# Step slots by class of router, router exps inside the mixer's table sessions, and run 0's ups ahead of its weights' transposes

### What is the reference?

```python
def ffn(x):                                  # E=64 experts of 32, top 8; 2 shared experts of 256
    probs = softmax(x @ router_w + router_b)
    tw, ti = top_k(probs, 8); tw /= sum(tw)
    routed = sum_e cw_e * (silu(x @ w1[e] + b1[e]) @ w2[e] + b2[e])   # cw_e: tw where ti == e
    return routed + sum_s (silu(x @ sw1[s] + sb1[s]) @ sw2[s] + sb2[s])
def mixer(u):                                # 4 heads of 64, state 128
    z, xBC, dt = split(u @ W_in.T)
    x, B, C = split(silu(causal_conv4(xBC) + conv_b)); dt = softplus(dt + dt_bias)
    state = state * exp(dt * A) + dt * B x;  y = state C + D x
    return rmsnorm(y * silu(z)) * norm_w @ W_out.T
```

### What was edited?

The one router table becomes a table for each class of run: the first, those alone (1, 2 and 15), and the others by r modulo 3. The mixer's table gets other slots and an anchor one slot later. The exps of the runs of the three modular classes fall into slots of the mixer's two exp sessions and are issued there, without table loads of their own. `xn_hi` is copied from `r_xT` in SBUF, as a step with a slot of its own. In the first run `cwT` stands at slot 3, so that the ups of slots 0 to 3 are issued ahead of it. TensorE gets 12 products on constants at the start and 4 behind the first transposes.

```diff
-SSM_FIRST, SSM_EVERY = 30, 30
-RT = dict(stats=-17, moments=-17, rstd=-16, xn=-15, xnT=-13, logits=-11, peak=-11, shifted=-10, exp=-9,
-          top=-7, rest=-7, top_probs=-6, cwq=-5, cwT=-3, rows_out=0,
-          ffn_y=BLOCKS + LAG, ffn_yT=BLOCKS + LAG + 1, store=BLOCKS + LAG + 5)
+RT = dict(rows_out=0, ffn_y=23, ffn_yT=24, store=33)
+ROUTER = {
+    "first": dict(stats=-20, moments=-18, rstd=-19, xn=-15, xnT=-12, xn_hi=-11, logits=-8, peak=-7, shifted=-9,
+             exp=-7, top=-3, rest=-2, top_probs=-4, cwq=-3, cwT=3, rows_out=1),
+    "alone": dict(stats=-19, moments=-17, rstd=-17, xn=-17, xnT=-14, xn_hi=-13, logits=-11, peak=-11, shifted=-8,
+             exp=-10, top=-7, rest=-6, top_probs=-7, cwq=-5, cwT=-2),
+    0: dict(stats=-19, moments=-17, rstd=-14, xn=-16, xnT=-14, xn_hi=-6, logits=-13, peak=-13, shifted=-12, exp=-11,
+       top=-11, rest=-7, top_probs=-6, cwq=-3, cwT=-1),
+    1: dict(stats=-16, moments=-16, rstd=-15, xn=-14, xnT=-12, xn_hi=-11, logits=-11, peak=-11, shifted=-11, exp=-9,
+       top=-9, rest=-8, top_probs=-5, cwq=-4, cwT=-4),
+    2: dict(stats=-29, moments=-29, rstd=-28, xn=-28, xnT=-25, xn_hi=-11, logits=-23, peak=-23, shifted=-22,
+       exp=-21, top=-9, rest=-9, top_probs=-8, cwq=-7, cwT=-5),
+}
+WARM_UP = 12
+WARM_GAP = 4
+SSM_FIRST, SSM_EVERY = 31, 30
-Z_AT, Z_BANK = [3, 4, 8, 6], "daac"
+Z_AT, Z_BANK = [3, 4, 9, 6], "daac"
-CHAN_AT, CHAN_BANK = [7, 10, 11, 13], "dcda"
+CHAN_AT, CHAN_BANK = [6, 10, 12, 13], "dcda"
-MT = dict(stats=-5, moments=-5, rstd=-4, xn=-3, xnT=-1, xT_lo=0, neg_abs=9, exp=10, softplus=11,
-          time=11, sums=18, taps=[1, 1, 2], conv_silu=4, seg_rhs=[12, 13, 14, 15], seg=[18, 18, 18, 19],
-          decays=18, pre=20, mix=21, main=23, y=23, state_dec=21, yT=26, rms=27, out=28)
+MT = dict(stats=-6, moments=-6, rstd=-6, xn=-5, xnT=-1, xT_lo=-1, neg_abs=9, exp=10, softplus=10, time=10, sums=18,
+     taps=[1, 2, 2], conv_silu=4, seg_rhs=[12, 12, 16, 17], seg=[15, 18, 18, 19], decays=18, pre=21, mix=21,
+     main=23, y=23, state_dec=22, yT=27, rms=27, out=28)
...
+def class_of(r):
+    return "first" if r == 0 else "alone" if r in (1, 2, len(RUNS) - 1) else r % 3
+STEPS = [dict(RT, **ROUTER[class_of(r)]) for r in range(len(RUNS))]
+EXP_SLOT = [run_start(r) + STEPS[r]["exp"] for r in range(len(RUNS))]
+SESSIONS = [anchor(b) + MT[name] for b in range(BATCHES) for name in ("exp", "decays")]
...
+        if rel == STEPS[r]["xn_hi"]:
+            nc.scalar.activation(m.xn_hi[:, r % 2, :], m.r_xT[:, r % 2, :], ACT.Copy).then_inc(s["xn_hi"], 1)
-        if rel == RT["exp"]:
+        if rel == STEPS[r]["exp"] and EXP_SLOT[r] not in SESSIONS:
...
+    def session_exps(n):
+        for r in range(len(RUNS)):
+            if EXP_SLOT[r] == n:
+                router_exp(r)
...
         nc.scalar.activation(m.ln_u[:, :], m.exp_na[:, :], ACT.Ln, bias=1.0).then_inc(s["ln_u"], 1)
+        session_exps(anchor(b) + MT["exp"])
...
                              b_ps[:, 0:3 * TPB * NH], ACT.Exp).then_inc(s["b_read"], 1)
+        session_exps(anchor(b) + MT["decays"])
...
+    def keep_busy(count):
+        for _ in range(count):
+            nc.tensor.matmul(d_ps[:, 0:P], m.ones[:, :], m.ones[:, :], start=True, stop=True)
+    pe.wait_ge(s["consts"], 1)
+    keep_busy(WARM_UP)
```

More of the change, by code:

```diff
@@ L80, in anchor @@
     return SSM_FIRST + SSM_EVERY * b
+def class_of(r):
[3 more added lines that the diff above has]
+SESSIONS = [anchor(b) + MT[name] for b in range(BATCHES) for name in ("exp", "decays")]
 def runs_at(n):
-    return [(r, n - run_start(r)) for r in range(len(RUNS)) if RT["stats"] <= n - run_start(r) <= RT["store"]]
+    return [(r, n - run_start(r)) for r in range(len(RUNS)) if STEPS[r]["stats"] <= n - run_start(r) <= RT["store"]]
 def mixers_at(n):
@@ L155, in bank_uses @@
             for name in ("xnT", "logits", "cwT", "ffn_yT"):
-                if rel == RT[name]:
+                if rel == STEPS[r][name]:
                     use("b", name, r)
@@ L311, in sync_program @@
         for r, rel in runs_at(n):
-            if rel == RT["rows_out"]:
+            if rel == STEPS[r]["rows_out"]:
                 rows_out(r)
@@ L316, in sync_program @@
         for r, rel in runs_at(n):
-            if rel == RT["store"] and RUNS[r][0] == 1:
+            if rel == STEPS[r]["store"] and RUNS[r][0] == 1:
                 store(r)
@@ L372, in router @@
     def router(r, rel):
-        if rel == RT["xnT"]:
+        if rel == STEPS[r]["xnT"]:
             bank_free("b", "xnT", r)
@@ L376, in router @@
             transposed(b_ps, [m.r_xn[:, r % 2, t, :] for t in range(TPB)], s["b_ready"])
-        if rel == RT["logits"]:
+            if r == 0:
+                keep_busy(WARM_GAP)
+        if rel == STEPS[r]["logits"]:
             bank_free("b", "logits", r)
@@ L385, in router @@
             last.then_inc(s["b_ready"], 1)
-        if rel == RT["cwT"]:
+        if rel == STEPS[r]["cwT"]:
             bank_free("b", "cwT", r)
@@ L390, in router @@
                        s["b_ready"])
-        if rel == RT["ffn_yT"]:
+        if rel == STEPS[r]["ffn_yT"]:
             bank_free("b", "ffn_yT", r)
@@ L516, in router @@
     def router(r, rel):
-        if rel == RT["xnT"]:
+        if rel == STEPS[r]["xnT"]:
+            act.wait_ge(*done(s["xn_lo"], r - 2))
             act.wait_ge(*done(s["b_ready"], nth_use("b", "xnT", r)))
             nc.scalar.activation(m.r_xT[:, r % 2, :], b_ps[:, :], ACT.Copy).then_inc(s["r_xT"], 1)
-            nc.scalar.activation(m.xn_hi[:, r % 2, :], b_ps[:, :], ACT.Copy).then_inc(s["b_read"], 1)
-        if rel == RT["exp"]:
+            act.wait_ge(*done(s["r_xT"], r))
+            act.sem_inc(s["b_read"], 1)
+        if rel == STEPS[r]["xn_hi"]:
+            nc.scalar.activation(m.xn_hi[:, r % 2, :], m.r_xT[:, r % 2, :], ACT.Copy).then_inc(s["xn_hi"], 1)
+        if rel == STEPS[r]["exp"] and EXP_SLOT[r] not in SESSIONS:
             if r:
                 nc.scalar.preload_act_table(ACT.Exp)
-            act.wait_ge(*done(s["shifted"], r))
-            nc.scalar.activation(m.probs[:, r % 2, :, :], m.logits[:, r % 2, :, :], ACT.Exp
-                                 ).then_inc(s["probs"], 1)
+            router_exp(r)
             if r == 0:
@@ L535, in router @@
             act.sem_inc(s["b_read"], 1)
-        if rel == RT["ffn_y"]:
+        if rel == STEPS[r]["ffn_y"]:
             act.wait_ge(*done(s["down_done"], run_start(r) + BLOCKS - 1))
@@ L541, in router, with router_exp @@
                                  scale=0.5).then_inc(s["ffn_y"], 1)
+    def router_exp(r):
+        act.wait_ge(*done(s["shifted"], r))
+        nc.scalar.activation(m.probs[:, r % 2, :, :], m.logits[:, r % 2, :, :], ACT.Exp).then_inc(s["probs"], 1)
+    def session_exps(n):
+        for r in range(len(RUNS)):
+            if EXP_SLOT[r] == n:
+                router_exp(r)
     def softplus_exps(b):
@@ L632, in scalar_program @@
         for r, rel in runs_at(n):
-            if rel != RT["ffn_y"]:
+            if rel != STEPS[r]["ffn_y"]:
                 router(r, rel)
@@ L653, in router @@
         p = r % 2
-        if rel == RT["stats"]:
+        if rel == STEPS[r]["stats"]:
             if side:
@@ L663, in router @@
             last.then_inc(s["r_stats"], 1)
-        if rel == RT["moments"]:
+        if rel == STEPS[r]["moments"]:
             dve.wait_ge(*done(s["r_stats"], r))
@@ L668, in router @@
             last.then_inc(s["r_moments"], 1)
-        if rel == RT["xn"]:
+        if rel == STEPS[r]["xn"]:
             dve.wait_ge(*done(s["r_rstd"], r))
@@ L681, in router @@
                                     ).then_inc(s["b_read"], 1)
-        if rel == RT["peak"]:
+        if rel == STEPS[r]["peak"]:
             dve.wait_ge(*done(s["b_read"], nth_use("b", "logits", r)))
             nc.vector.tensor_reduce(m.peak[:, p, :], m.logits[:, p, :, :], AX.X, ALU.max).then_inc(s["peak"], 1)
-        if rel == RT["top"]:
+        if rel == STEPS[r]["top"]:
             dve.wait_ge(*done(s["probs"], r))
@@ L689, in router @@
             last.then_inc(s["top"], 1)
-        if rel == RT["rest"]:
+        if rel == STEPS[r]["rest"]:
             dve.wait_ge(*done(s["top"], r))
@@ L876, in router @@
         p = r % 2
-        if rel == RT["rstd"]:
+        if rel == STEPS[r]["rstd"]:
             root(m.r_var[:, p, :], m.r_moments[:, p, :, 1], m.r_rstd[:, p, :], s["r_moments"], s["r_var"],
                  s["r_rstd"], r)
-        if rel == RT["xnT"]:
-            pool.wait_ge(*done(s["r_xT"], r))
-            pool.wait_ge(*done(s["b_read"], nth_use("b", "xnT", r)))
+        if rel == STEPS[r]["xn_hi"]:
+            pool.wait_ge(*done(s["xn_hi"], r))
             nc.gpsimd.tensor_tensor(m.xn_lo[:, p, :], m.r_xT[:, p, :], m.xn_hi[:, p, :].bitcast(F32), ALU.subtract
                                     ).then_inc(s["xn_lo"], 1)
-        if rel == RT["shifted"]:
+        if rel == STEPS[r]["shifted"]:
             pool.wait_ge(*done(s["peak"], r))
@@ L889, in router @@
```

(4 more changed lines are left out.)

### Where does the old version spend its time?

How to read it: one execution, slowest core, us unless ns; L and a number is a source line. 1 busy time by engine, 2 the same in 40 slices (tenths; PEclk the granted TensorE clock), 3 DMA queues, 4 the chain that set the end, 5 groups by cost and what they waited for, 6 DMA issues and landing times.

```text
span 791.5 us, 10587 instructions
## 1 busy us (share of the span) xinstructions
PE 725.0 (92%) x2992; PEld 484.5 (61%) x2992; DVE 460.9 (58%) x1273; ACT 454.1 (57%) x761; POOL 250.1 (32%) x412
## 2 busy tenths in 40 slices
PE   1999979997999799979997999799979997999997
PEld 1655646764666477646665776476647764776663
DVE  4255475666576666656765765567557655673433
ACT  3455757566556564655674647555746475454542
POOL 4112053415331543154314431443144324431100
PEclk9999999998999899999998999899989999999999
DMA  7445433232233232322332333323323323244453
GB/s 273 106 121 125 125 77 98 74 90 86 67 94 97 61 101 80 99 87 83 96 87 67 97 92 85 87 67 94 87 66 101 94 81 99 82 105 123 116 138 103
DMA packets 53705, 77.44 MB, mean 98 GB/s; under 512 B 17808, under 2 KB 17936, under 8 KB 53264
## 3 DMA queue, kind: packets, MB, share of 16 engines
q1 hardware_dynamic: 53360, 76.49, 34.8%
q10 hardware_dynamic: 288, 0.29, 0.1%
HBM read 72.51 MB, written 4.19 MB: 97 GB/s over the span
## 4 chain that ended last, share of the span: by engine, by line
PE 56%; DVE 21%; ACT 11%; issue 4%; SPq 3%; DMA 3%; POOL 2%; DVEq 0%; POOLq 0%; ACTq 0%
PE acc_ps L366 21%; PE up_ps L352 6%; PE up_ps L353 5%; PE up_ps L354 5%; DVE hidden L648 5%; DVE gate_chan L757 4%; SPq L294 3%; PE b_ps L334 2%; ACT up_ps L512 2%; PE d_ps L486 2%; PE b_ps L383 2%; PE acc_ps L370 2%; ACT L530 1%; ACT L523 1%; DMA gates<-gate_rows 1%
## 5 line engine op out<-in xcount | busy, mean ns | idle before, releaser
L366 PE MATMUL acc_ps<-hidden,w 128*128 128x512 f32 x640 | 332.7, 606 | 0.9 <-DVE hidden L648 0.9
L648 DVE TENSOR_TENSOR hidden<-up_ps,gates 128x512 f32<-128x512 f32 x256 | 173.4, 687 | 256.9 <-ACT up_ps L512 223.5
L512 ACT ACTIVATE up_ps<-up_ps,small 128x512 f32<-128x512 f32 x256 | 168.1, 662 | 222.1 <-PE up_ps L354 221.7
L352 PE MATMUL up_ps<-xn_hi,w_hi 128*128 128x512 f32 x320 | 247.5, 773 | 13.3 <-DVE hidden L648 13.3
L353 PE MATMUL up_ps<-xn_lo,w_hi 128*128 128x512 f32 x320 | 128.5, 402 | 0.0
L354 PE MATMUL up_ps<-xn_hi,w_lo 128*128 128x512 f32 x320 | 128.1, 400 | 0.0
L366 PEld LDWEIGHTS acc_ps<-hidden,w 128*128 128x128 f32 x640 | 110.5, 192 | 23.9 <-issue 6.9
L352 PEld LDWEIGHTS up_ps<-xn_hi,w_hi 128*128 128x128 f32 x320 | 62.1, 194 | 97.3 <-issue 58.2
L353 PEld LDWEIGHTS up_ps<-xn_lo,w_hi 128*128 128x128 f32 x320 | 62.2, 194 | 70.3 <-issue 69.6
L354 PEld LDWEIGHTS up_ps<-xn_hi,w_lo 128*128 128x128 f32 x320 | 61.5, 192 | 14.9
L512 ACT ACTIVATE hidden<-up_ps,small 128x512 f32<-128x512 f32 x64 | 44.0, 688 | 35.0 <-PE up_ps L354 34.0
(11 more groups left out here) (178 smaller groups left out, 1098.9 us busy)
## 6 DMA issues: line engine op xcount, KB each, us to landing
gates<-gate_rows SPq DMA_DIRECT2D x1024, 64.0 KB, 2.0
gate_rows<-weights SPq DMA_DIRECT2D x64, 32.0 KB, 1.7
out_x<-x_res SPq DMA_DIRECT2D x8, 256.0 KB, 2.2
x_res<-in_x SPq DMA_DIRECT2D x1, 1536.0 KB, 13.6
w<-in_w SPq DMA_DIRECT2D x1, 1280.0 KB, 10.5
gate_chan<-in_w SPq DMA_DIRECT2D x1, 1024.0 KB, 7.9
x_res<-in_x SPq DMA_DIRECT2D x2, 256.0 KB, 7.2
seg<-in_win SPq DMA_DIRECT2D x1, 386.0 KB, 10.9
```

Source lines behind the costliest of these rows:

```text
L352: nc.tensor.matmul(o, wh, m.xn_hi[:, r % 2, :], start=True, stop=False)
L366: nc.tensor.matmul(m.acc_ps[:, :], m.w2[:, k * P:(k + 1) * P], m.hidden[:, n % RING, :], start=k == 0, stop=k == BLOCKS - 1).then_inc(s["d ...
L512: nc.scalar.activation(o if is_routed(n) else m.hidden[:, n % RING, :], o, ACT.Silu, bias=m.small[:, C_B1 + block_of(n):C_B1 + block_of(n) ...
L648: nc.vector.tensor_tensor(m.hidden[:, n % RING, :], m.up_ps[n % UP_BANKS][:, :], m.gates[:, g % GATE_RING, :], ALU.mult).then_inc(s["gated ...
```

### How long did it take before?

| | |
|---|---|
| median of 3 runs | 793.53 us (792.33 to 794.29) |
| profiled execution, own time | 794.56 us |
| its span | 791.5 us |
| mean granted TensorE clock | 0.972 |
| busy: TensorE, VectorE, ScalarE, GpSimd | 725.0 (92%), 460.9 (58%), 454.1 (57%), 250.1 (32%) us |

### Did it help?

New time over old: 0.9621, so faster.

| | before | after |
|---|---|---|
| median | 793.48 us (792.33 to 794.29) | 763.1 us (762.33 to 764.74) |
| span of the profiled execution | 791.5 us | 760.3 us |
| mean granted TensorE clock | 0.972 | 0.980 |
| busy: TensorE, VectorE, ScalarE, GpSimd | 725.0, 460.9, 454.1, 250.1 us | 721.2, 497.2, 422.6, 257.4 us |

The ratio to the time before is 0.9621, 95% interval 0.9601 to 0.9641: 30 us less. TensorE does the same work, and 16 products on constants more; its idle time (span less busy) fell from 66.5 to 39.1 us. VectorE is 36 us busier with the same instructions, and ScalarE 31 us less busy.

The account below looks back on a forecast made before the run. The prediction took TensorE to bound the kernel, 725 of 791.5 us busy, with time lost on late router inputs. Terms: 14 (r_xn) + 8 (clock) + 6 (cwq) + 8 (table loads) + 1 (start) = 37 us, so 756 us, range 738 to 780.

Parts of the forecast that it names:

- the largest term: TensorE's waits for r_xn outside the start: rstd behind two tiles, not three, and dA earlier; 14 of 18.7 us go.
- dA, one slot earlier: dA formed a slot earlier, with rstd behind two tiles: about 3 us less at each late r_xn.
- cwq, 6 us expected: TensorE's wait for cwq behind segment products: of 8.9 us outside the start some 6 go, two tiles now following cwq.
- Table loads, 8 us expected: ScalarE: twelve of sixteen router exps move into mixer sessions; 24 loads, 31 us, vanish; a quarter counts, 8 us.
- Clock, 8 us expected: TensorE's mean clock of 0.972 costs about 22 us of the span; perhaps 8 come back with fewer stops.
- The start, 1 us expected: Early ups fill TensorE's idle at the program's start, but the gates' DMA queue ends last there: 1 us.
- The way to slower: Session exps wait for shifted, ScalarE's silus stand behind, TensorE starves 3 us at each of twelve: 803 us; slower 0.06.

### Why was the prediction right in its time, and wrong in its largest term?

The forecast was 756 us, range 738 to 780; measured were 763.1 us, 30 us less where 37 were expected. The direction and the size hold, but the parts are other than they were put. That the sum came so near is partly luck: the largest term, 14 us for r_xn, did not come, and TensorE's waits for `hidden` went, for which the forecast had no term.

**The main cause: TensorE no longer stands waiting for cwq and for hidden.** The wait for cwq, GpSimd's normed weights, fell from 15.2 us (6.3 us of it at the start) to 0.7 us, that for hidden, VectorE's gated tiles, from 13.3 to 3.3 us, while that for r_xn stayed (27.3 and 24.1 us); in all, TensorE's idle time fell by 27 us, a part of it at the start, where it works on constants instead. What did it for cwq is shown in part: with the exps' own table loads, the segment tiles ahead of cwq, the old start and a third tile ahead of rstd all put back, the wait for cwq is 16.1 us again, and the kernel takes 784.0 us, so 21 of the 30 us are given back. Put back alone, these parts cost 10, 5, 2.5 and -6 us: they don't add. What ended the waits for hidden stays open: no slots that were put back brought them again.

**dA, one slot earlier in the forecast's terms: it counts, but its share is not known.** In the kernel before, softplus and the time steps, which form dA, stood in VectorE's queue behind taps of the convolution, and VectorE was idle for 3.72 us ahead of those taps, waiting for ScalarE. dA, GpSimd's segment products, the router's rstd and r_xn all came behind. The mixer's table has dA one slot earlier, but its anchor one slot later, so in the whole schedule dA kept its slot, and the taps went behind it; beside the even mixers it comes 2.5 us earlier against TensorE's transposes of `ffn_y`. With softplus and time a slot later and nothing else changed, the kernel takes 784.5 us, 21 us more, and TensorE's wait for r_xn grows from 24.1 to 45.8 us. But dA then comes 1.0 us later than before the change by the same transposes, so these 21 us are not its part of the 30. dA alone moved in the old kernel was not tried.

**r_xn, 14 us expected: the step failed.** It had named two reasons: rstd behind two segment tiles in place of three, and dA a slot earlier, 3 us together at each place, so that 14 of 18.7 us of waiting outside the start would go. In the middle of the program the wait did not fall; it rose to 22.0 us. Four waits fell from about 4.3 us to 2.33 us, and four new ones of 3.2 us stand where the r_xn of the class r modulo 3 = 2 was moved beside the odd mixers' products. At the first four, beside the even mixers, rstd came 2.0 us sooner behind dA and dA 1.4 us sooner against TensorE's stop, about as the step had it, but the four scalings took 3.37 us in place of 1.88 us. So the tile in front of rstd was worth little: with a third tile back ahead of it these waits were 2.83 us, and the kernel took 757 us, no longer than without. The new waits partly take the place of old ones: before, these stretches of the odd mixers held waits for hidden and for cwq.

What the step had left out is that GpSimd's products hold up VectorE's scaling. Where rstd comes ahead of two tiles, the four scalings run beside these and take 3.4 us in place of 1.1 us. With GpSimd held until r_xn was scaled, the kernel took 750.6 us, so this overlap held some 12 us back, more than the 7 us by which the forecast was too low; 8 us of it were idle time of TensorE, the rest went with a higher granted clock (0.984 to 0.990 for 0.973 to 0.980). The Trainium skill says, under "SBUF — State Buffer", section "Who interferes with whom", that a VectorE instruction in a mode that takes both its ports, which a `tensor_scalar` can enter, contends with GpSimd, and that the loser is blocked for the whole instruction. The trace agrees in that the scalings were held up: GpSimd's products went on each 1.0 us, and the scalings, about 0.28 us each with GpSimd held, took on average 0.84 us. In which mode they ran, no run here shows.

**cwq, 6 us expected: about right in size.** With all tiles ahead of cwq again the kernel took 768.3 us, 5 us more. But the tiles are not all of it: with the table loads alone put back, the wait for cwq is 8.2 us.

**Table loads, 8 us expected, a quarter of 31 us: right in size in the changed kernel, where putting them back alone cost 10 us.** But they are no saving by themselves. With the loads alone taken out of the kernel before, the time fell by 0.3% only (790.2 us), and its waits for r_xn and cwq stayed. Either the loads began to count once the later inputs were out of the way, or it matters that two of the three classes got them back in other slots than they had; the runs don't tell these apart.

**Clock, 8 us expected: less came.** A mean of 0.972 over 791.5 us lacks 22 us of full clock, one of 0.980 over 760.3 us lacks 15 us; but the other three executions of the changed kernel stood at 0.973 to 0.975 and lack 19 to 21 us. So 2 to 7 us came back.

**The start, 1 us expected:** with its old steps the kernel took 765.6 us, 2.5 us more, not clear of the scatter.

**The way to slower**, exps in the mixer's sessions that hold ScalarE for their shifted logits, did not come about: ScalarE was idle ahead of the routers' exps for 4.7 us in all, 3.3 before. The 803 us put on it don't follow from 3 us at each of twelve exps, which are 36 us.

Left open: what ended the waits for hidden, why two of the old settings, the third tile ahead of rstd and the convolution's slots, are some 5 us better than the changed kernel, at higher granted clocks (0.984 to 0.995), and which of the remaining slots the last microseconds belong to.

### What carries over to other kernels?

Where engines work in order, follow a late input back through every queue to the first instruction that stood behind something it did not need; here that was dA behind taps of the convolution, two engines away from where TensorE waited, and one slot later cost 21 us. When a table's anchor moves too, count the slots of the whole schedule: here dA kept its slot, and the taps went behind it. An instruction moved forward is worth what its new neighbours leave of it: see which other engine works in the stretch it moves into. A cost on an engine with slack can be worth 2 us in one schedule and 10 us in another, so the same part should be taken out of the old kernel and put back into the new one before it is given a price.

### What did the runs show of the hardware?

A VectorE `tensor_scalar` of 128 x 128 float32 from SBUF to SBUF, four of which take 1.11 us with GpSimd held, was drawn out to 3.4 to 4.04 us for four beside back-to-back GpSimd products of 1.04 us, while GpSimd kept its pace of one product each 1.0 us. `tensor_tensor` with both inputs in SBUF (mix) went from 766 to 924 ns on average, and hidden, with one input in PSUM, stayed at 686 ns (687 before). Beside mix GpSimd lost too: one mix took 0.98 us, and GpSimd's skip, which began 0.4 us after it, 1.06 us, where they took 0.69 and 0.61 us in the kernel before.

The clock did not follow from the length of one wait here. After waits of 2.33 us the changed kernel's granted clock was 1.00 in one stretch and 0.79 in another with the same steps. Behind a wait of 3.16 us that ended at 179.05 it was 1.00, and behind one of 3.17 us that ended at 325.43 it stood at 0.50, the level of 1.2 GHz, for a whole stretch of 5 us (TensorE busy, and the clock behind the five engines' columns):

```profile
180.00:185.00 5.00, 4.54 (x24) 3.01 (x22) 4.93 (x9) 2.93 (x5) 4.14 (x5) 1.00 0.57 122
...
250.00:255.00 5.00, 2.67 (x13) 1.63 (x11) 4.81 (x8) 1.83 (x4) 3.48 (x4) 1.00 0.16 47
...
325.00:330.00 5.00, 4.57 (x11) 3.13 (x12) 4.93 (x9) 1.58 (x3) 4.86 (x9) 0.50 0.31 80
...
400.00:405.00 5.00, 2.89 (x9) 1.88 (x10) 4.96 (x7) 0.61 (x2) 1.89 (x2) 0.79 0.12 42
```
